# Zero products of the last slots, cut into narrow weight loads on tiles of the array

**Profile.** How to read it: one execution, slowest core, us unless ns; L and a number is a source line. 1 busy time by engine, 2 the same in 40 slices (tenths; PEclk the granted TensorE clock), 3 DMA queues, 4 the chain that set the end, 5 groups by cost and what they waited for, 6 DMA issues and landing times.

```text
span 356.6 us, 23466 instructions; the slowest of 8 cores (350.9 to 356.6 us)
## 1 busy us (share of the span) xinstructions
PE 339.2 (95%) x10082; PEld 317.5 (89%) x10082; DVE 261.3 (73%) x1283; ACT 239.5 (67%) x1178; POOL 116.8 (33%) x330
## 2 busy tenths in 40 slices
PE   6967789999999999999999999999999999999996
PEld 2546658999999999999999999999999999999974
DVE  3573888998897977777777777777777777677743
ACT  2241665776777777777777777777777777767742
POOL 2000221333333333333333333333333333333311
PEclk9676856999999999999999999999999999999999
DMA  7994000000000000010000010000000010001000
GB/s 149 329 292 179 2 3 5 4 33 8 4 33 6 35 4 34 5 35 5 34 6 33 6 35 4 34 6 11 27 6 33 5 35 6 33 5 36 4 33 32
DMA packets 5432, 14.12 MB, mean 40 GB/s; under 512 B 720, under 2 KB 976, under 8 KB 5328
## 3 DMA queue, kind: packets, MB, share of 16 engines
q1 hardware_dynamic: 5328, 12.62, 11.3%
HBM read 8.43 MB, written 4.19 MB: 35 GB/s over the span
## 4 chain that ended last, share of the span: by engine, by line
PE 87%; DVE 6%; DMA 2%; ACT 2%; issue 2%; SPq 0%; POOLq 0%; POOL 0%; ACTq 0%; DVEq 0%
PE acc L384 29%; PE acc L374 26%; PE acc L354 16%; PE acc L356 8%; PE acc L350 3%; DMA w_in<-wz 2%; PE acc L314 1%; PE acc L498 1%; PE acc L302 1%; DVE x_peak_parts L656 1%; DVE z L762 1%; DVE arg L775 1%; DVE h_parts L783 1%; DVE w_lo_rec L721 1%; ACT gate L561 1%
## 5 line engine op out<-in xcount | busy, mean ns | idle before, releaser
L762 DVE TENSOR_REDUCE z<-acc 128x32 f32<-128x64 f32 (+1 forms) x389 | 94.3, 244 | 67.8 <-PE acc L384 46.9
L354 PE MATMUL acc<-x_parts,w_hi_in 128*128 128x128 f16 (+1 forms) x768 | 120.9, 244 | 0.0
L374 PE MATMUL acc<-h_parts,w_in 128*128 128x16 f16 x2816 | 110.4, 169 | 0.9 <-ACT h_parts L602 0.6
L356 PE MATMUL acc<-x_parts,w_lo_in 128*128 128x64 f16 (+1 forms) x768 | 110.8, 206 | 0.0
L384 PE MATMUL acc<-h_parts,w_in 128*128 128x32 f16 x2816 | 107.6, 176 | 0.3
L883 POOL TENSOR_TENSOR x_leaked<-h,leak 128x64 f32<-128x64 f32 x127 | 42.7, 336 | 190.1 <-DVE h_parts L783 190.1
L374 PEld LDWEIGHTS acc<-h_parts,w_in 128*128 128x128 f16 x2816 | 92.8, 96 | 5.5 <-ACT h_parts L602 3.3
L384 PEld LDWEIGHTS acc<-h_parts,w_in 128*128 128x128 f16 x2816 | 89.6, 96 | 0.8 <-DVE h_parts L783 0.3
L354 PEld LDWEIGHTS acc<-x_parts,w_hi_in 128*128 128x128 f16 x768 | 71.6, 99 | 2.9
L356 PEld LDWEIGHTS acc<-x_parts,w_lo_in 128*128 128x128 f16 x768 | 71.8, 100 | 0.0
L561 ACT ACTIVATE gate<-z 128x32 f32<-128x32 f32 x256 | 51.0, 201 | 26.9 <-DVE z L762 11.4
(11 more groups left out here) (91 smaller groups left out, 287.7 us busy)
## 6 DMA issues: line engine op xcount, KB each, us to landing
out<-outs SPq DMA_DIRECT2D x15, 256.0 KB, 2.2
x_in<-x SPq DMA_DIRECT2D x5, 512.0 KB, 16.6
w_rec<-wh SPq DMA_DIRECT2D x4, 512.0 KB, 11.3
x_in<-x SPq DMA_DIRECT2D x6, 256.0 KB, 9.4
w_in<-wz SPq DMA_DIRECT2D x2, 512.0 KB, 6.2
w_in<-wx SPq DMA_DIRECT2D x2, 512.0 KB, 10.1
out<-outs SPq DMA_DIRECT2D x1, 192.0 KB, 2.7
out<-outs SPq DMA_DIRECT2D x1, 64.0 KB, 1.6
```

The costliest lines, as they stand in the source:

```text
L354: nc.tensor.matmul(acc, w_hi[layer][W_IN][:, k, cols], x_parts[:, :, :, k, :], start=False, stop=False, skip_group_check=True)
L356: mm = nc.tensor.matmul(acc[:, 0], w_lo[layer][W_IN][:, k, cols], x_parts[:, 0, :, k, :], start=False, stop=False, skip_group_check=True)
L374: mm = nc.tensor.matmul(acc[:, 0, at, :], w_rec(layer, step, 1)[:, k, g * P:(g + 1) * P], h_parts[layer][:, k, 0, :], start=first and step ...
L762: nc.vector.tensor_reduce(z[layer][:, of(ks), :], acc(chunk), AXIS.X, ALU.add).then_inc(z_made[layer], 1)
```

**Old kernel.**

| What | Value |
|---|---|
| time, median of 3 runs | 358.75 us (358.44 to 358.84) |
| span of the profiled execution, slowest core | 356.6 us |
| spans of the 8 cores | 350.9 to 356.6 us |
| TensorE matmul busy | 339.2 us, 95% |
| VectorE, ScalarE, GpSimd busy | 73%, 67%, 33% |
| granted clock, mean of the profiled core | 0.952 |
| granted clock, 318 to 353 us | 1.00 |
| zero products of the change (line 498) | 25, from 323.2 to 352.2 us |

**Reference program.**

```python
def reference(x, cond, W, b0, alpha, Wx, Wh, b1):      # x: 128 x 128 steps x 512
    # layer 0: h = cond; at each step
    #   gate = sigmoid(h @ W[:, :D].T + x_t @ W[:, D:].T + b0)
    #   h = tanh(h * (1 - alpha) + gate * x_t)
    x = x + layer0(cond, x)
    # layer 1: h = cond; at each step
    #   h = tanh(x_t @ Wx + b1 + h @ Wh)
    return x + layer1(cond, x)
```

**Modification.** The 25 products of zeros are replaced by one block in each of the same eleven slots, chosen by the slot number modulo 4. A block has weights of the first layer's input matrix, cut to 32 or 64 columns, and streams zeros. The output goes to the partitions of one quarter (or half) of the same spare bank, and successive products go round the quarters or halves. The blocks are 64 products of 32 columns (slots 120, 124, 128, 132), 64 of 16 columns (121, 125, 129, 133), 32 of 32 columns on halves (130, 134) and 16 of 256 columns (131).

```diff
--- before.py
+++ after.py
@@ -56,7 +56,8 @@
 SECOND_FROM = 5
 
 FILL = (0, 0, 2, 3, 0, 0, 3)
-LATE_FILL = {120: 2, 121: 2, 124: 2, 125: 2, 128: 3, 129: 3, 130: 1, 131: 1, 132: 3, 133: 3, 134: 3}
+LATE_FILL = (120, 121, 124, 125, 128, 129, 130, 131, 132, 133, 134)
+QUARTER = P // 4
 
 
 MATRICES = IN0, REC0, IN1, REC1 = range(4)
@@ -423,6 +424,34 @@
                             pe.wait_ge(scale_row_made[1], 1 + epoch_of(c * CHUNK[1]))
                         pe.wait_ge(x_lo_made[1], nth_piece(1, (c + 1) * CHUNK[1] // PIECE - 1))
                     product_in(layer, c, g, ks)
+
+            def quarter(bank, n, width):
+
+                at = n % 4
+                return bank[at * QUARTER:(at + 1) * QUARTER, :width]
+
+            def fill_32_wide(bank):
+                for n in range(64):
+                    nc.tensor.matmul(quarter(bank, n, 2 * B), w_hi[0][W_IN][:, n // 16, n % 16 * QUARTER:(n % 16 + 1) * QUARTER],
+                                     zeros[:, :2 * B], start=True, stop=True)
+
+            def fill_16_wide(bank):
+                for n in range(64):
+                    nc.tensor.matmul(quarter(bank, n, B), w_hi[0][W_IN][:, n // 16, n % 16 * QUARTER:(n % 16 + 1) * QUARTER],
+                                     zeros[:, :B], start=True, stop=True)
+
+            def fill_halves(bank):
+                for n in range(32):
+                    nc.tensor.matmul(bank[n % 2 * P // 2:(n % 2 + 1) * P // 2, :2 * B],
+                                     w_hi[0][W_IN][:, n // 8, n % 8 * P // 2:(n % 8 + 1) * P // 2],
+                                     zeros[:, :2 * B], start=True, stop=True)
+
+            def fill_256_wide(bank):
+                for n in range(16):
+                    nc.tensor.matmul(quarter(bank, n, 2 * P), w_hi[0][W_IN][:, n // 16, n % 16 * QUARTER:(n % 16 + 1) * QUARTER],
+                                     zeros[:, :2 * P], start=True, stop=True)
+
+            LATE_FILLS = (fill_32_wide, fill_16_wide, fill_halves, fill_256_wide)
 
             pe.wait_ge(zeroed, 1)
             keep_warm(6, acc0_bank[0][0][:, :])
@@ -494,8 +523,7 @@
                         pe.wait_ge(z_made[0], nth(0, ALONE - 1))
                     else:
                         pe.wait_ge(z_made[1], nth(1, ALONE - 1))
-                    for n in range(LATE_FILL[at]):
-                        nc.tensor.matmul(spare_bank[:, :], zeros[:, :P], zeros[:, :], start=True, stop=True)
+                    LATE_FILLS[at % 4](spare_bank)
 
                 if at == EPOCH_TURN:
                     pe.wait_ge(arg0_made, nth(0, t, 0))
```

**Forecast.** Bound in its last slots by a chain through TensorE once a slot; block costs of 3.9, 3.0, 0.6 and up to 1.2 us sum to 7.5 to 8.7 us over 358.6 us: 366.5 us predicted, range 360.0 to 374.5 us.

**After the run.** Run time went up by 3.4%.

The changed kernel takes 370.3 us (370.14 to 371.36, 4 runs), the kernel before 358.6 us in the same job. The ratio is 1.034 (95% interval 1.032 to 1.036), so it is 11.7 us slower. Every ratio here rests on executions in the faster of two states of the chip; one execution in the slower state, 369.45 us of the kernel without zeros, is in a range and in no ratio.

A forecast was written before the change was run, and what follows sets the result against it.

The forecast's parts named there:

- the forecast side: Whole kernel: slower by over 0.2%, chance 0.89; within 0.2% had 0.08, faster by over 0.2% had 0.03.
- the sum: Added block times beyond the gaps, slots 120 to 134: 7.5 to 8.7 us on top of 358.6 us.
- The pair sets a pace of 25 ns: New narrow blocks: each weight load with its product takes 25 ns, even with narrow loads; a block of 64 takes 1.6 us.
- The 0.2 us a slot: Slots 120, 121, 124, 125: about 0.2 us guessed idle inside a slot, taken off to leave 1.0 us added each.
- tiles working side by side: Rival for all blocks: tiles load and stream together, some 7 ns a pair, 358.6 us; chance of within 0.2%: 0.08.
- The 16 products of 256 columns: Slot 131: 1.7 us one after the other, 1.2 us beyond the gap; side by side on four tiles, no cost.
- No loss of clock, since TensorE stays as busy: Whole kernel: the clock does not fall with the new blocks, so no time was added for it.
- The gaps between slots: Idle time left behind the zero products: none in slot 120, 0.21 us from slot 128, 0.27 us in slot 131.

**Why the prediction came out near and its reasons did not.**

The time, 370.3 us, lies inside the forecast range of 360.0 to 374.5 us and on the forecast side, but the step forecast was 7.9 us and the measured one 11.7 us, and the sum was made of the wrong terms. That it came near is luck.

**The main cause is the number of instructions.** Code for TensorE arrives in pieces of 16 KB, each good for 128 pairs of weight load and product. From one stop's end to the next, 128 pairs on, took 3.4 to 4.2 us over all cores, about 27 to 33 ns a pair. The changed blocks use up a pair in 9 ns, so TensorE runs dry and stands for 0.2 to 1.6 us a time, 5.3 us in all on the profiled core, and each of these stops ends 2.3 to 2.9 us after a transfer of code began. Two kernels with the same tiles and the same streamed columns as the full products before show what the number costs: with 4 to 12 long products a block 359.05 us, with 32 or 64 narrow ones 370.7 us.

**The second cause is the clock.** The blocks stream two fifths of what they replace: a column on a quarter of the array counted as a quarter, 5,120 columns against 12,800 (25 x 512). With the changed blocks' columns in a quarter of the products there was no stop, but the clock fell and the kernel took 362.3 us; with no zeros at all it took 362.5 us. With 12,800 columns in long products on tiles the clock stayed up and it took 359.05 us. In steps from before: tiles 0.7 us, weaker streaming 3.3 us, number of products 8.0 us, together 12.0 against the 11.7 us measured.

The same steps in the profiled executions, from the start of the block of slot 120 to the end of the slowest core, leave out what differs between cores before slot 120: 33.3 us before, 34.3 with long products on tiles, 36.3 with a quarter of the products, 45.2 in the changed kernel. That makes 1.0, 2.0 and 8.9 us. The last step holds the stops, blocks up to 0.26 us longer (0.59 against 0.33 in slot 120), and further falls of the clock; these parts were not measured singly.

**"The pair sets a pace of 25 ns" failed.** It was read from pairs with full loads and carried over to tiles. On tiles a block of 64 took 0.59 us and not 1.6 us. With full loads in the place of the narrow ones the block did take 1.60 us, and that kernel took 371.6 us, where the sum gave 366.1 to 367.3 us: its blocks alone make 9.6 us, and waits and the clock the rest. The 0.2 us a slot that the forecast took off as a guess, for idle time inside slots 120, 121, 124 and 125, were not there to take. The forecast named tiles working side by side as its rival, at 7 ns a pair, and that was right about the pace; its conclusion, 358.6 us, was not, as a pair that is quick to run is still two instructions to deliver. In the Trainium skill, "TensorEngine Tiling (Array Packing)", section "Instruction Overhead" puts about 60 cycles on each matmul; at 2.4 GHz that is 25 ns, an estimate from the page's figure. The full loads agree, with 25 ns a pair; the 9.2 ns a pair on tiles do not.

**The 16 products of 256 columns overlapped.** The forecast left open whether they take 1.7 us one after the other or side by side cost nothing. They took 0.97 us in slot 131 at a clock of 0.5, and 0.55 us at full clock in the kernel with a quarter of the other products, against a gap of 0.48 us. The second way was right, but for some 0.1 us.

**"No loss of clock, since TensorE stays as busy" failed.** With full loads TensorE had no stop ahead of the first fall on seven of eight cores, and the clock still was 0.57 on the mean over 4 us of the profiled one. Those loads streamed 18,432 columns in all, more than the 12,800 before, so the total of columns alone does not decide. What it is about short products that loses the clock, and how much the stops add, the runs do not show.

**The gaps between slots were right.** The forecast read 0 to 0.27 us of them behind the zero products, and what outgrows them shifts the end: with full loads a block of 1.60 us, in the place of 0.43 us, put the next block off by all of the difference. The kernel is bound there by a chain through TensorE. The two errors, a block summed 1.0 us too long and two costs not seen, nearly cancelled.

**What to carry to other kernels.**

Count TensorE's instructions as well as its columns: read the size of the code transfers from the profile, and here keep any stretch of 128 pairs longer than 3.4 to 4.2 us. Products that only keep the clock up should be few and long; 25 of 512 columns did it, and 100 of 512 columns on quarter tiles, but 592 short ones and 160 of 64 to 256 columns did not. A stop inside a run of products without a wait, at the same product on every core, marked "issue", with a transfer of code 2 to 3 us before its end, points at code delivery.

**What the runs showed that was not expected.**

- The kernel before already works close to the delivery: in its last 40 us the shortest distance of two code transfers was about 3.7 us on the profiled core, against 3.4 to 4.2 us from one stop's end to the next in the changed kernel. It has no stop.
- Quarter tiles stream side by side: eight products of 512 columns in 0.55 us, where two over the whole array took 0.43 us. The turn to tiles and the turn back took about 0.1 us each.
- A TensorE without a stop can lose its clock: with 64 full loads of 16 or 32 columns a block it fell to 1.2 GHz on every core, on seven of them with no stop ahead.
- A transfer of code began only 1.1 to 1.3 us after TensorE had gone on from the stop before, and its stop ended 2.3 to 2.9 us after that, which makes up the 3.4 to 4.2 us. This fits one piece of code fetched ahead, but no run varied it. Whether the stores of the output (256 KB, landing in 2.2 us) lengthen it was not tried.
